# A graph attention layer pair: the first 256 targets of layer one computed from edge counts, and counts built eleven tiles a turn

## The diff under test

Layer one starts at chunk 17 and has 108 turns. Its targets below 256 are computed from counts as layer two's are, in one block over the last sixteen turns (92 to 107), after all counts are flushed. To be done by then, counts are built eleven tiles a turn in 89 turns. The chunks at the border drop the edges whose target is below 256. The puts are spread differently over the turn, six of the eleven a turn later than their tile; bins are 40 targets wide in place of 32; the window sums of a chunk are added two turns later in place of one. The path for unordered input is changed to follow layer one (not run with these inputs).

```diff
+SKIPPED = 17
+BOTH = 2
+HEAD_TURN = 92
-BT = 8
-NB = 122
-HALF = 4
+BT = 11
+NB = 89
+HALF = 6
-SW = 32
+SW = 40
-SLOTS = [1, 1, 1, 1, 1, 1, 1, 1]
-LATE = 3
+SLOTS = [1, 1, 1, 2, 2, 1, 2, 1]
+LATE, PUT_LATE = 3, 6
...
+    FIRST = [SKIPPED, FIRST_TAIL]
...
     def chunks_of(l):
-        return NCH if l == 0 else TAIL_CHUNKS
+        return NCH - FIRST[l]
     def first_of(l):
-        return 0 if l == 0 else FIRST_TAIL
+        return FIRST[l]
...
-            for c in range(rounds * RING, NCH):
-                turn(c // RING, c % RING)
+            for c in range(rounds * RING, chunks_of(0)):
+                turn(c // RING, c % RING, (0, c - HEAD_TURN) if c >= HEAD_TURN else None)
...
                     if u == 0:
-                        sp.wait_ge(s["head_free"], b + 1)
+                        if l == 0:
+                            sp.wait_ge(s["flushed"], 16 * NB)
+                            sp.wait_ge(s["seen_summed"], 1)
+                        sp.wait_ge(s["head_free"], b + l + 1)
...
-                    if l == 1 and isinstance(c, int) and c == FIRST_TAIL:
-                        link(dve.tensor_scalar(c_s[:, 0, :], c_dl[:, r, 0, :], head_end, -OFF_CODE, ALU.is_lt, ALU.mult))
+                    if isinstance(c, int) and c < FIRST[l] + (BOTH if l == 0 else 1):
+                        link(dve.tensor_scalar(c_s[:, 0, :], c_dl[:, r, 0, :], float(DW) if l == 0 else head_end, -OFF_CODE, ALU.is_lt, ALU.mult))
...
+                    if l == 0 and u == 0 and at == 0:
+                        sum_seen()
+                        make_nodes()
...
                 def turn(i, r, head=None):
-                    before = step(i, r, -1)
+                    before = step(i, r, -2)
...
+                    if l == 0:
+                        put(i, r, 0, at)
+                        put(i, r, 1, at)
...
                     prepare(*step(i, r, 2))
+                    if l == 0:
+                        put(i, r, 2, at)
...
                     if l == 0:
-                        put(i, r, 0, at)
+                        put(i, r, 3, at)
                     head_work(head, 0)
                     expand(*step(i, r, 2))
+                    if l == 0:
+                        put(i, r, 4, at)
...
                     if l == 0:
-                        put(i, r, 1, at)
+                        put(i, r, 5, at)
                         onehots(i, r, 0)
...
                     if l == 0:
-                        put(i, r, 2, at)
+                        put(i, r, 6, at)
+                        put(i, r, 7, at)
                         onehots(i, r, 1)
                     head_work(head, 3)
                     split_windows(*step(i, r, 2))
                     if l == 0:
-                        for slot in range(3, 5):
-                            put(i, r, slot, at)
+                        put(i, r, 8, at)
+                        put(i, r, 9, at)
                     head_work(head, 4)
                     add_windows(*before, starts)
                     if l == 0:
-                        for slot in range(5, BT):
-                            put(i, r, slot, at)
+                        put(i, r, 10, at)
                     head_work(head, 5)
```

More of the change, by code:

```diff
@@ L113, in gat_kernel @@
     NT = NB * BT
-    assert sum(SLOTS) == BT and AT_PLACES == GROUPS and AT_PLACES + BT <= 16
-    assert NT <= COL_TILES and COL_TILES == COL_GROUPS * BLOCK and NB < NCH
+    assert sum(SLOTS) == BT and AT_PLACES == GROUPS and AT_PLACES + BT == 16
+    assert NT <= COL_TILES and COL_TILES == COL_GROUPS * BLOCK and NB + LATE <= HEAD_TURN and HEAD_TURN + BLOCK_TURNS == NCH - SKIPPED
     assert N == BLOCK * KN and BUILT >= HEAD_CHUNKS * CE and TAIL_CHUNKS >= RING + DB * BLOCK_TURNS
     def chunks_of(l):
-        return NCH if l == 0 else TAIL_CHUNKS
+        return NCH - FIRST[l]
     def first_of(l):
-        return 0 if l == 0 else FIRST_TAIL
+        return FIRST[l]
     with ExitStack() as ctx:
@@ L174, in gat_kernel @@
         flag_two = sb("flag_two", [P, 1], I32)
-        head_viol = sb("head_viol", [1, 8])
+        head_viol = sb("head_viol", [1, 10])
         node_a = sb("node_a", [P, 2, KN])
@@ L324, in gat_kernel @@
         head_in = either[1][-HP:]
+        built = dict(cols_in=32, cols_ready=1, cols_turned=4, cols_made=4, oh_made=4 * NB, built=NT, binned=NT, carried=NB - 1, flushed=16 * NB,
+                     bins_clear=NB, seen_ready=NB)
+        one_block = dict(node_in=32, node_made=1, counts_in=16, none_made=KN, topped=KN, x_made=PAIRS, t_made=PAIRS, exp_made=PAIRS, p_made=PAIRS, applied=PAIRS,
+                         top_ready=1, top_turned=1, rows_ready=1, rows_spread=1, row_copied=1, head_free=2)
+        after_one = [list(zip(either[0], [built[k] for k in build_names.split()])),
+                     list(zip(either[1], [one_block[k] for k in head_names.split()] + [16 * NW // HP] * HP))]
+        left = [{k: dict(after_one[l]).get(v, 0) for k, v in g[l].items()} for l in range(2)]
+        for l in range(2):
+            g[l].update(zip(by_pool, either[0][-len(by_pool):]))
+            left[l].update({k: 16 * TILES * l for k in by_pool})
         def since(eng, sem_, value):
@@ L400, in all_landed, with edges_one, edges_two @@
                 eng.wait_ge(ring[name][r], 16 * passes * len(range(r, count, RING)))
-        def edges(eng, unordered, fast, general, l):
-            with eng.If(unordered < 1):
-                fast(l)
+        def edges_one(eng, flagged, fast, general, count_on=None, decide=None):
+            with eng.If(flagged < 1):
+                fast(0)
+            if count_on:
+                with eng.Else():
+                    count_on()
+            if decide:
+                decide()
+            eng.wait_ge(s["flag_two_ready"], 1)
+            again = eng.value_load(flag_two[0:1, 0:1], min_val=0, max_val=1)
+            with eng.If(again > 0):
+                general(0)
+        def edges_two(eng, flagged, fast, general):
+            with eng.If(flagged < 1):
+                fast(1)
             with eng.Else():
-                general(l)
+                general(1)
         def window_starts(engine, c):
@@ L491, in load_windows @@
                     starts = window_starts(mybir.EngineType.SP, base + i * RING + r)
-                    since(sp, "awin_split", l * NCH + i * RING + r + 1 - RING)
+                    since(sp, "awin_split", l * chunks_of(0) + i * RING + r + 1 - RING)
                     passed()
@@ L515, in flush, with load_nodes @@
                     sp.dma_start(counts_d[:, bass.ds(at * (KN // 4), SW * KN // 4)], bins_w[0:BLOCK, r % 2, :]).then_inc(s["flushed"], 16)
+                def load_nodes():
+                    sp.dma_start(node_a[0:BLOCK, 0, :], table[0:N, C + 1:C + 2].rearrange("(p k) c -> p (k c)", k=KN),
+                                 allow_slow_non_contiguous=True).then_inc(s["node_in"], 16)
+                    sp.dma_start(head_a[:, :, :], table[0:DCAP, C + 1:ROW].rearrange("(b p) c -> p b c", p=P),
+                                 allow_slow_non_contiguous=True).then_inc(s["node_in"], 16)
                 def load_head(b, u):
                     if u == 0:
-                        sp.wait_ge(s["head_free"], b + 1)
+                        if l == 0:
+                            sp.wait_ge(s["flushed"], 16 * NB)
+                            sp.wait_ge(s["seen_summed"], 1)
+                        sp.wait_ge(s["head_free"], b + l + 1)
                         passed()
@@ L537, in turn @@
                         flush(*step(i, r, -1))
-                    elif head:
+                    if l == 0 and isinstance(i, int) and i * RING + r == HEAD_TURN - 3:
+                        load_nodes()
+                    if head:
                         load_head(*head)
@@ L543, in load_first @@
                     since(sp, "prep_made", c)
[L544 to L552, removed]
+                    at = (base + c) * CE
+                    for k, (ap, shift) in enumerate(((src, 0), (dst, 0), (dst, 1), (dst, -1))):
+                        sp.dma_start(t_int[0:CT, c, k, :], ap[at + shift:at + shift + CE].rearrange("(t p) -> t p", p=P)).then_inc(s["prep_in"], 16)
                 for c in range(3):
@@ L587, in make_state @@
                 def make_state(w):
-                    since(sp, g[l]["gi_written"], 16 * w)
+                    since(sp, g[l]["gi_written"], left[l]["gi_written"] + 16 * w)
                     passed()
                     sp.dma_start(g_init[0:BLOCK, :, :], of_window(table, w)).then_inc(g[l]["gi_in"], 16)
-                    sp.wait_ge(g[l]["gi_ready"], w + 1)
+                    sp.wait_ge(g[l]["gi_ready"], left[l]["gi_ready"] + w + 1)
                     passed()
@@ L600, in tile @@
                 def tile(t):
-                    since(sp, g[l]["e_scattered"], 16 * t)
+                    since(sp, g[l]["e_scattered"], left[l]["e_scattered"] + 16 * t)
                     passed()
@@ L610, in general @@
```

(117 more changed lines are left out.)

105 lines of the change are left out of this document (48 added, 57 removed).

## The program it belongs to

```python
def _gat_conv(x, src, dst, W, a_src, a_dst, b, n_nodes):
    h = x @ W.T
    alpha_s = h @ a_src
    alpha_d = h @ a_dst
    e = _leaky(alpha_s[src] + alpha_d[dst], NEG_SLOPE_ATT)
    m = jax.ops.segment_max(e, dst, num_segments=n_nodes)
    ex = jnp.exp(e - m[dst])
    z = jax.ops.segment_sum(ex, dst, num_segments=n_nodes)
    alpha = ex / z[dst]
    msg = h[src] * alpha[:, None]
    return jax.ops.segment_sum(msg, dst, num_segments=n_nodes) + b
...
residual = x                      # x has been through a layernorm and relu
h = _gat_conv(x, src, dst, W1, att_src1, att_dst1, b1, N)    # self loops added to the edges
h = _leaky(_graph_norm(h, ...), NEG_SLOPE_ACT)
h = _gat_conv(h, src, dst, W2, att_src2, att_dst2, b2, N)
h = _graph_norm(h, ...)
return _leaky(h + residual, NEG_SLOPE_ACT)
```

## Where the time went without the edit

| profiled execution | 7182.07 us, span 7180.0 us |
|---|---|
| GpSimd | busy 5033.1 us (70%), 5300 gathers |
| TensorE matmuls | busy 4800.6 us (67%) |
| VectorE | busy 4223.9 us (59%) |
| ScalarE | busy 3641.7 us (51%) |
| chain that ended last | GpSimd 69%, issue 23%, TensorE 4%, DMA 2%, VectorE 1% |
| granted TensorE clock, mean | 0.549 of full speed |

### Profiler output for the unedited kernel

How to read it: one execution, slowest core, us unless ns; L and a number is a source line. 1 busy time by engine, 2 the same in 40 slices (tenths; PEclk the granted TensorE clock), 3 DMA queues, 4 the chain that set the end, 5 groups by cost and what they waited for, 6 DMA issues and landing times.

```text
span 7180.0 us, 124043 instructions
## 1 busy us (share of the span) xinstructions
PE 4800.6 (67%) x27808; PEld 3608.5 (50%) x27808; DVE 4223.9 (59%) x11609; ACT 3641.7 (51%) x9859; POOL 5033.1 (70%) x5319
## 2 busy tenths in 40 slices
PE   4677777677767777777777655666666665656655
PEld 4555555555555555555555434544544444445442
DVE  5666666666666666666666343565565565555645
ACT  2454444444444444444445444655656556556544
POOL 2777777777777777777777427777777777777750
PEclk7555555555555555555555555575575675665765
DMA  4222222222222222222222232222222222232223
GB/s 125 54 56 54 56 56 56 54 56 56 56 54 56 56 55 55 56 56 54 56 56 56 46 81 61 52 62 63 56 59 62 60 62 56 61 69 49 62 43 103
DMA packets 366160, 430.07 MB, mean 60 GB/s; under 512 B 198243, under 2 KB 264692, under 8 KB 364742
## 3 DMA queue, kind: packets, MB, share of 16 engines
q0 software_dynamic: 169600, 268.99, 19.0%
q1 hardware_dynamic: 192799, 151.05, 7.8%
q10 hardware_dynamic: 3250, 4.80, 0.2%
HBM read 349.17 MB, written 76.33 MB: 59 GB/s over the span
## 4 chain that ended last, share of the span: by engine, by line
POOL 69%; issue 23%; PE 4%; DMA 2%; DVE 1%; SPq 0%; POOLq 0%; ACT 0%; DVEq 0%; ACTq 0%
POOL big L712 69%; PE bank L1278 1%; PE bank L1051 1%; DMA y_d<-room 1%; PE bank L1116 0%; DMA out_dram<-room 0%; DMA room<-y_d 0%; PE bank L1279 0%; DMA big<-in_x_dram 0%; PE bank L1275 0%; SPq L436 0%; PE bank L1290 0%; DMA big<-z_parts 0%; DMA room<-in_x_dram 0%; DMA t_int<-dst_pad 0%
## 5 line engine op out<-in xcount | busy, mean ns | idle before, releaser
L712 POOL DMA_INDIRECT big<-table,c_idx x5300 | 5017.7, 947 | 1927.4 <-issue 1614.5
L1116 PE MATMUL bank<-room,big 128*98 128x64 f32 x10600 | 1843.5, 353 | 0.6
L801 ACT ACTIVATE side<-bank 64x512 bf16<-64x512 f32 (+1 forms) x1484 | 799.4, 539 | 2050.7 <-PE bank L1081 1988.3
L1116 PEld LDWEIGHTS bank<-room,big 128*98 128x98 f32 x10600 | 1732.9, 266 | 36.2 <-ACT big L789 21.9
L789 ACT ACTIVATE big<-big,c_w 128x97 f32<-128x97 f32 x5300 | 1514.0, 364 | 0.1
L1081 PE MATMUL bank<-ident,room 128*64 128x128 f32 x5300 | 1353.9, 401 | 133.1 <-ACT side L801 77.9
L1201 PE MATMUL bank<-ident,c_v 128*25 128x128 f32 x212 | 86.7, 409 | 1383.4 <-DVE c_v L1573 1383.4
L1081 PEld LDWEIGHTS bank<-ident,room 128*64 128x64 f32 x5300 | 776.7, 164 | 334.1 <-issue 174.1
L1142 PE MATMUL bank<-arena 128*125 128x250 bf16 x1952 | 646.8, 435 | 233.0 <-DVE arena L1471 197.6
L1471 DVE TENSOR_TENSOR arena<-bank,arena 125x500 f32 x976 | 662.5, 679 | 218.7 <-DVE arena L1471 84.6
L1201 PEld LDWEIGHTS bank<-ident,c_v 128*25 128x25 f32 x212 | 24.8, 117 | 1439.7 <-DVE c_v L1573 1392.9
(11 more groups left out here) (251 smaller groups left out, 5704.5 us busy)
## 6 DMA issues: line engine op xcount, KB each, us to landing
big<-table,c_idx POOLq DMA_INDIRECT x5300
counts_d<-arena SPq DMA_DIRECT2D x122, 390.6 KB
big<-table SPq DMA_DIRECT2D x125, 193.4 KB
a_win<-table SPq DMA_DIRECT2D x1060, 0.5 KB
arena<-counts_d SPq DMA_DIRECT2D x5, 3125.0 KB
room<-y_d SPq DMA_DIRECT2D x75, 187.5 KB, 2.4
t_int<-dst_pad SPq DMA_DIRECT2D x627, 12.5 KB
table<-room SPq DMA_DIRECT2D x50, 193.4 KB
```

Of the source, the lines that this page charges most:

```text
L712: pool.indirect_dma_start(rows[:, r, t, :], None, table, bass.IndirectOffsetOnAxis(ap=c_idx[:, r, t:t + 1], axis=0)).then_inc(ring["gather ...
L801: act.activation(onehot_t[0:W, k % TURN_BUFS, 0:n * P], psX[0:W, 0:n * P], ACT.Copy).then_inc(s["onehot_copied"], 1)
L1116: last = pe.matmul(bank_sum[PAIR[r]][0:SUMS, k * W:(k + 1) * W], rows[:, r, t, 0:SUMS], onehot[:, r, t, :], start=(t % GT == 0), stop=(t % ...
```

## On the chip

New time over old: 0.9261, so faster.

The kernel after takes 6649.15 us (median of four runs, 6648.93 to 6656.52), beside 7181.64 us for the kernel before on the same chip: a ratio of 0.9261, 95% interval 0.9245 to 0.9277. It is 532 us faster; 6656 us had been forecast.

A forecast was written before the change was run, and what follows sets the result against it. GpSimd's gathers, one every 1.25 us, were taken to set the pace, with the added work fitting on other engines: 7179 - 531 (gathers left out) + 8 (longer drain) = 6656 us, between 6640 and 6735.

The forecast's parts named there:

- 531 us off for the 425 gathers: Layer one: 17 of 125 chunks left out, 425 gathers at 1.25 us each, all on the path that sets the end.
- The pace of a gather: GpSimd issues one gather every 1.25 us in both layers, waiting only 0.3 us for its own issue; 31.25 us a turn.
- The denser building: Building turns: three more bin additions and three eighths more one-hot operations, 2.0 and 1.8 us of VectorE, fit beside the gathers.
- 23.4 us of VectorE work: VectorE in a building turn: 19.6 us busy before plus 2.0 and 1.8 us added, to fit into 31.25 us.
- The two waits that the prediction named: VectorE before the change: 4.4 us a turn for gathers, 2.7 us for the previous chunk's sums; the second should go.
- the 3.8 us of new work: VectorE in a building turn: 2.0 us of bin additions and 1.8 us of one-hot operations added.
- TensorE's load: TensorE in a building turn: 22.3 us, gaining about 2 us of build matmuls, which still fits.
- The wait for the chunk's sums: VectorE's 2.7 us a turn for the previous chunk's sums should go, since windows are added a turn later.
- The block from counts: Layer one's block of 256 targets runs in sixteen turns that no longer build and, like layer two's, hold the pace.
- The drain: End of layer one: may drain some 8 us longer because the block ends in the last turn; an estimate.
- The strongest way to the other side: VectorE's and TensorE's mutual waits stretch 89 building turns to 38 us, 601 us in all, time 7249 us; slower: chance 0.03.
- The milder stretch: Building turns stretch about 1 us each, called more likely than 38 us turns; the range's upper end allows for it.

## Afterwards

### Why the prediction was right

**The main cause.** Layer one issues 425 gathers fewer, and GpSimd's gathers, one every 1.25 us, set the length of every turn before and after. With 16 of the 17 skipped chunks put back and everything else of the change kept, the kernel took 7152.73 us. That is 31.7 us under the 7184.45 us of the kernel before, measured beside it, and one chunk's 25 gathers are 31.3 us. The prediction took 531 us off for the 425 gathers; the span fell by 533.1 us.

**The pace of a gather was read rightly.** A gather is busy 947 ns before and 946 ns after, with 0.3 us of issue between two, in both traces. The Trainium skill says in "Perfetto Trace Analysis", section "DMA Instruction — SWDGE (GPSIMD)", that the profiled end of such an instruction is the end of descriptor generation and not of the data's movement. The traces agree: the last gather of the kernel after is busy 0.94 us, and its data lands 2.43 us after the same start. It is the issuing, then, that fills GpSimd; that fewer bytes a gather would leave the pace alone was not tried.

**The denser building is hidden, but the room was mis-sized.** The prediction set 23.4 us of VectorE work against a turn of 31.25 us, which leaves about 8 us of room before VectorE would set the pace. The work was about right (22.9 us busy). The room was not: with five of 25 gathers dropped a building turn fell to 29.0 us and no further (the kernel took 6033.86 us), so the room is 2.2 us. The step that was mis-sized counted all of VectorE's idle time as room. Of its 8.3 us of idle time in a building turn after the change, 1.9 us are a wait for gathers. The rest is gaps where its loop returns (1.0 us a turn on the average) and short waits for its own results, for TensorE and for ScalarE; with the five gathers dropped, 6.2 us of idle time stayed. The two waits that the prediction named in the kernel before, 4.4 us for gathers and 2.7 us for the sums of the chunk before, less the 3.8 us of new work, would have given 3.3 us. The time came out right because 2.2 us is still above zero.

**TensorE's load went the other way.** It was expected to rise from 22.3 us a turn by about 2 us, and it was 21.9 us. One build matmul took 402 ns in place of 435 ns, at a granted clock of 0.57 in these turns in place of 0.50. Of the two levels, 1.2 and 2.4 GHz, 0.50 is the lower one throughout and 0.57 a mean of both. No run shows what raised it, and the time does not hang on it, since TensorE did not set the pace.

**The wait for the chunk's sums need not have gone.** The prediction took its end, 2.7 us a turn, as part of the room. With the sums added one turn later as in the kernel before, the kernel took 6653.12 us, a ratio to the kernel before of 0.9259 against 0.9261: in the fuller turn that wait is 1.1 us and fits.

**The block from counts runs behind the gathers.** That was expected, as in layer two. Without the block the kernel took 6653.86 us, at the same ratio to the kernel before, 0.9261.

**The drain was over-estimated.** 8 us were allowed for a longer end of layer one. From the landing of the last gather to the first transfer of the norm it was 25.7 us before (4048.9 to 4074.6 us) and 27.4 us after (3510.9 to 3538.2 us): 1.7 us. Without the block it was 25.9 us (3516.3 to 3542.2 us), so most of the 1.7 us is the block, which ends in the last turn. In all, outside the gathers 2.6 us were won at the start (the first gather at 132.2 in place of 134.8 us), 3.4 us lost between the layers (198.7 for 195.3 us without gathers, the drain among them) and 1.1 us at the end.

**The strongest way to the other side** was a building turn of 38 us, from engines waiting on each other over eleven tiles. The other engines need 29.0 us. The milder stretch, about 1 us a turn, did not come either: a gather leaves every 1.25 us before and after. (The 7249 us given for the first leave out the 8 us of the drain; with them it is 7257 us.)

### What to carry to other kernels

Where one engine issues without a gap and waits for nobody, its instruction count times its period is the time, and work put on the others is free as long as their own turn stays shorter. Don't take that room from busy shares: here 8.3 us of a building turn were idle on VectorE and 2.2 us were room. The wait for the shared resource is a better guide where it is even from turn to turn (1.9 us against 2.2 us in building turns) and a poor one where it is not (5.9 us against 3.5 us in layer two). Measure the room by making the pacing engine's part smaller and looking where the turn stops falling. Here that is 2.2 us in building turns and 31.25 - 27.7 = 3.5 us in layer two, so cutting gathers inside a turn will soon give nothing, while leaving out whole turns gave all of theirs.

### What the runs showed of the hardware

VectorE stands 3.98 us where its loop of four turns returns, 0.73 us at the same place in other turns: the return costs some 3.2 us, every 125 us, and is in no group's busy time. The Trainium skill says in "Runtime: NRT & Kernel Launch", section "Instruction fetch mechanics", that a taken branch to a target outside the window of fetched instructions forces a fetch before execution goes on. The trace fits that, since the gap comes with the loop's return; no run here separates the fetch from the branch itself. In the kernel before the same return lies under the longer wait for gathers (4.4 us a turn). It can still be seen there in the start of the register load: where the loop returned it came 3.3 us after the start of the turn's last put (2045.5 against 2042.2 us), and in the turn before and the two after it came together with that put. The load is 1.10 us long for the sixteen places of a building turn, and 0.6 us for the five of a turn of layer two.
